# First cross attention: key work interleaved with the attention over groups of four heads

## Time and profile before

| | |
|---|---|
| median of three runs | 5288.71 us |
| profiled execution, its time and span | 5287.98 us, span 5286.3 us |
| mean granted TensorE clock of the profiled execution | 0.89 |
| first load of the stage issued, first load of the next stage issued | 214.79 us, 1838.82 us |
| stretch 425 to 628 us: busy PE, DVE, ACT, POOL of 203 us | 157.22, 131.81, 109.84, 15.42 us; clock 0.84 |
| stretch 606 to 631 us (one group): PE, DVE, ACT of 25 us | 22.85, 16.85, 15.51 us; clock 1.00 |
| exponential 128x512 | 595 ns, in pairs 1.08 us |
| VectorE maximum of 1024 columns, of 561 columns | 1225 ns, 732 ns |
| VectorE add of 256 f32 columns from PSUM; ScalarE square of 256 | 425 ns; 411 ns |
| values product of one tile (eight matmul records) | 0.64 us |
| GpSimd multiply of 1024 f32 columns | 2359 ns |

### The profile page before, as it was taken

The page is one execution under the profiler, slowest core; times in us unless marked ns, Lnnn a source line. Parts: engine busy times, 40 slices in busy tenths (PEclk is TensorE's granted clock), DMA queues, the critical chain, the costliest instruction groups (busy, mean ns, idle before and its releaser), DMA issues. The chain is left out here.

```text
span 5286.3 us, 77514 instructions
## 1 busy us (share of the span) xinstructions
PE 4314.7 (82%) x26055; PEld 2894.4 (55%) x26055; DVE 3235.6 (61%) x6188; ACT 2605.7 (49%) x4743; POOL 722.1 (14%) x601
## 2 busy tenths in 40 slices
PE   7567877877877756940579999999999999999899
PEld 4333333333333344620247878777777778778744
DVE  4466666666666552234866666666666666666575
ACT  4346455455455421100246666666666666666400
POOL 0011011011001042033041111121212111110000
PEclk9778878878877878975689999999999999999899
DMA  0000000000000024743000000000000000000000
GB/s 22 19 7 8 1 8 8 1 7 8 4 5 4 31 114 136 210 133 118 0 25 1 7 7 1 13 1 14 1 13 1 14 1 13 1 1 1 7 0 16
DMA packets 92791, 129.75 MB, mean 25 GB/s; under 512 B 13848, under 2 KB 79680, under 8 KB 91072
## 3 DMA queue, kind: packets, MB, share of 16 engines
q1 hardware_dynamic: 83200, 99.79, 6.1%
q0 software_dynamic: 9216, 25.18, 1.4%
HBM read 91.90 MB, written 33.03 MB: 24 GB/s over the span
## 5 line engine op out<-in xcount | busy, mean ns | idle before, releaser
L2205 PE MATMUL xb_pS<-xb_qe,xb_eT 128*128 128x256 f32 x3328 | 847.2, 385 | 34.6 <-ACT xb_qe L2045 22.4
L2282 PEld LDWEIGHTS xb_pV<-xb_eK,xb_sc 128*128 128x128 f32 x6656 | 780.0, 192 | 54.8 <-issue 43.5
L2282 PE MATMUL xb_pV<-xb_eK,xb_sc 128*128 128x129 f32 x6656 | 781.4, 276 | 4.0 <-ACT xb_sc L2124 4.0
L2066 ACT ACTIVATE xb_sc<-xb_pS,xb_rk 128x256 f32<-128x256 f32 x1536 | 638.7, 473 | 209.9 <-PE xb_pS L2205 189.1
L2205 PEld LDWEIGHTS xb_pS<-xb_qe,xb_eT 128*128 128x128 f32 x3328 | 590.6, 192 | 152.0 <-issue 55.2
L898 ACT ACTIVATE xa_probs<-xa_pS 128x512 f32<-128x512 f32 x832 | 451.4, 595 | 267.4 <-PE xa_pS L1016 263.3
L2012 DVE TENSOR_TENSOR xb_sc<-xb_sc,xb_pM 128x1664 f32<-128x1664 f32 x256 | 471.7, 1884 | 106.2 <-PE xb_pM L2303 104.9
L2189 PE MATMUL xb_pS<-xbw_wk,xb_eT 128*128 128x512 f32 x832 | 419.2, 595 | 5.2 <-ACT xb_sq L2051 5.2
L2124 ACT ACTIVATE xb_sc<-xb_sc 128x1664 f32<-128x1664 f32 x256 | 407.7, 1593 | 29.7 <-DVE xb_sc L2012 29.6
L799 DVE TENSOR_REDUCE xa_mpart<-xa_pM 128x1 f32<-128x1024 f32 x256 | 313.5, 1225 | 170.7 <-PE xa_pM L997 160.0
L1937 DVE TENSOR_REDUCE xb_kss<-xb_sq 128x4 f32<-128x512 f32 x416 | 283.9, 684 | 212.9 <-ACT xb_sq L2051 202.9
(11 more groups left out here) (454 smaller groups left out, 6139.2 us busy)
## 6 DMA issues: line engine op xcount, KB each, us to landing
exp_wa<-in_moe_w13T SPq DMA_DIRECT2D x64, 352.0 KB, 3.3
expert_in<-route_zeros SPq DMA_DIRECT2D x4, 2048.0 KB, 14.2
exp_xs<-expert_in SPq DMA_DIRECT2D x64, 128.0 KB, 2.4
exp_wb<-in_moe_w2T SPq DMA_DIRECT2D x64, 128.0 KB, 2.2
expert_out<-exp_yo SPq DMA_DIRECT2D x64, 128.0 KB, 2.1
xb_eT<-in_ctxT SPq DMA_DIRECT2D x8, 800.5 KB, 4.4
xa_eT<-in_ctxT SPq DMA_DIRECT2D x24, 256.0 KB, 2.7
xb_eK<-in_ctx_rows SPq DMA_DIRECT2D x8, 768.0 KB
```

Of the source, the lines that this page charges most:

```text
L2066: ins = nc.scalar.activation(dst, src, ACT.Copy, scale=r)
L2205: last = pe.matmul(pS[:, at_, (kt % 2) * S:(kt % 2) * S + S], eT[:, epar, kt * P:kt * P + P], qe[:, par, :], start=True, stop=True)
L2282: last = pe.matmul(pV[:, t, 0:HD + 1], sc[:, sp_, kt, t * P:(t + 1) * P], eK[:, par, kt, 0:HD + 1], start=kt == 0, stop=kt == KT - 1)
```

```diff
-                        if g * UNITS + u >= 2:
-                            pe.wait_ge(probs_ready, n - 1)
-                        for a in range(2):
-                            i = 2 * (u % 2) + a
-                            last = pe.matmul(pS[:, u % 2, a * S:(a + 1) * S], kT[:, g * G + i, kt * P:kt * P + P], qTs[:, g % 2, i, :],
+                def scores(n, g, kt):
+                    if not (isinstance(n, int) and n == 0 and kt == 0):
+                        pe.wait_ge(probs_ready, n * KT + kt)
+                    for i in range(G):
+                        last = pe.matmul(pS[:, i // 2, (i % 2) * S:(i % 2 + 1) * S], kT[:, g, i, kt * P:kt * P + P], qTs[:, g % 2, i, :],
...
+                def steps(b, more):                       # TensorE
                     for g in range(NGR):
...
+                        n = b * NGR + g
+                        gn = (g + 1) % NGR
                         for kt in range(KT):
...
+                            if kt < KT - 1:
+                                scores(n, g, kt + 1)
+                            elif more or g < 3:
+                                pe.wait_ge(t_drained, event(b, g, "S", more))
+                                scores(n + 1, gn, 0)
+                            if x == "O":
+                                outputs(n - 1, at)
+                            elif x and x[0] == "T":
+                                key_columns(n + 2, (g + 2) % NGR, int(x[1]), at)
+                            elif x and x[0] == "F":
+                                last_keys(gn, int(x[1]), at)
+                            elif x == "S":
+                                shifted(n + 1, gn, at)
...
+                            if 1 <= kt <= FILLS and (more or g < 3):
+                                fill(n + 1, gn, kt - 1, 0)
+                            if kt < NJ and (more or g < 1):
+                                project(n + 3, (g + 3) % NGR, kt, (b * 32 + 32 if g == 0 else b * 32 + 64))
+                            if 1 <= kt <= FILLS and (more or g < 3):
+                                fill(n + 1, gn, kt - 1, 1)
+                            values(n, g, kt)
...
+                        for kt in range(KT):              # ScalarE
...
+                            act.wait_ge(s_filled, n * KT + (kt + 1))
+                            if not (first(b) and g == 0 and kt < 2):
+                                act.wait_ge(pv_done, n * KT + (kt - 1))
+                            nc.scalar.activation(probs[:, (g * KT + kt) % 2, :], pS[:, :, :].rearrange("p a n -> p (a n)"), ACT.Exp,
+                                                 scale=SCALE).then_inc(probs_ready, 1)
+                            if kt == 0 and not (first(b) and g == 0):
+                                act.wait_ge(pv_done, n * KT)
+                                nc.scalar.activation(ysb[:, :], pY[:, :], ACT.Copy).then_inc(y_copied, 1)
+                            if kt < NJ and (more or g < 1):
+                                take_values(n + 3, (g + 3) % NGR, kt)
+                            if kt == NJ and (more or g < 1):
+                                squares(n + 3)
+                            if x and x[0] == "T":
+                                key_columns((g + 2) % NGR, int(x[1]), at)
...
+                            if x == "S":
+                                shifted((g + 1) % NGR, at)
+                            if kt == 12 and (more or g < 1):
+                                first_third(n + 3)
...
+                            if x == "O":                  # VectorE
+                                combine((g - 1) % NGR, at)
+                            if kt < NJ and (more or g < 1):
+                                take_keys(n + 3, (g + 3) % NGR, kt)
+                            if 1 <= kt <= FILLS and (more or g < 3):
+                                maximum(n + 1, kt - 1)
+                            if kt == NJ + 1 and (more or g < 1):
+                                sum_keys(n + 3)
...
+                            if kt == 11 and (more or g < 1):
+                                split_keys(n + 3, event(b, g, "T6", more))
...
+                def norm_keys(m):                         # GpSimd
+                    pool.wait_ge(summed, m + 1)
+                    chain.link(nc.gpsimd.tensor_tensor(kv[:, :], kv[:, :], eps[:, :], ALU.add))
+                    chain.link(nc.gpsimd.tensor_tensor(kr[:, :], kv[:, :], k.minus_half[:, 0:KT * G], ALU.pow))
+                    pool.wait_ge(kw_ready, m + 1)
+                    chain.link(nc.gpsimd.tensor_tensor(fl(kw[:, :, :, :]), fl(kw[:, :, :, :]), bcast(kr[:, :], HD), ALU.mult))
+                    nc.gpsimd.tensor_tensor(kw[:, :, :, :], kw[:, :, :, :], b13[:, :, :].unsqueeze(2).to_broadcast([P, KT, G, HD]),
+                                            ALU.add).then_inc(z_ready, 1)
```

More of the change, by code:

```diff
@@ L550, in cross_attention_0, with first, events, count @@
     PAD = 32
-    UNITS = KT * 2
-    HALF = 1024
+    CH = 4
+    NJ = (KT + CH - 1) // CH
+    NA = 8 * P
     FILLS = G * TB
-    assert LAST <= DROW and DROW + DCA <= P
+    SMALL = 15
+    assert LAST <= DROW and DROW + DCA <= P and KT == 13 and NGR == 4
+    BASE = 6 + 2 * 7 + 3
+    def first(b):
+        return isinstance(b, int) and b == 0
+    def events(b, g, more):
+        out = {} if first(b) and g == 0 else {0: "O"}
+        if more or g < 2:
+            out.update({i + 1: f"T{i}" for i in range(7)})
+        if more or g < 3:
+            out.update({8: "F0", 9: "F1", 11: "S"})
+        if g == 0:
+            out.update({} if first(b) else {10: "Y", 12: "W"})
+        elif more:
+            out.update({1: {10: "X", 12: "J"}, 2: {10: "C0", 12: "C1"}, 3: {10: "C2", 12: "C3"}}[g])
+        return [out[i] if i in out else None for i in range(KT)]
+    def count(b, g, more):
+        return len([x for x in events(b, g, more) if x])
+    FIRST = sum(count(0, g, True) for g in range(NGR))
+    EACH = sum(count(1, g, True) for g in range(NGR))
+    def event(b, g, what, more):
+        n = sum(count(b, i, more) for i in range(g)) + [x for x in events(b, g, more) if x].index(what) + 1
+        return BASE + n if first(b) else b * EACH + (BASE + FIRST - EACH + n)
+    LASTEVENT = BASE + FIRST + (B - 2) * EACH + sum(count(B - 1, g, False) for g in range(NGR))
     with Scope(nc, "xa") as s:
@@ L605, in cross_attention_0, with sequences @@
+        def sequences(eng, steps):
+            steps(0, True)
+            with eng.Fori(1, B - 1) as b:
+                steps(b, True)
+            steps(B - 1, False)
         with nc.Block() as block:
@@ L615, in _ @@
                 sp.dma_start(wdca[:, :], wdcad).then_inc(weights, 16)
[L616 to L624, removed]
+                rows(bq[:, :], bqd)
+                rows(bo[:, :], bod)
+                rows(bkv[:, :], bkvd)
+                rows(bv[:, 0, :], bkvd)
+                rows(bv[:, 1, :], bdcad)
+                rows(qnw[:, :], qnwd)
+                rows(qnb[:, :], qnbd)
+                for t in range(KT - 1):
+                    rows(w13[:, t, :], knwd)
+                    rows(b13[:, t, :], knbd)
+                for dst, main, dca in ((btail[:, :], bkvd, bdcad), (w13[:, KT - 1, :], knwd, dwd), (b13[:, KT - 1, :], knbd, dbd)):
                     rows(dst, main, 0, DROW)
                     rows(dst, dca, DROW, P)
[L627 to L636, removed]
+                sp.wait_ge(prepared, 1)
+                keys(0)
+                with sp.Fori(1, B) as b:
+                    sp.wait_ge(j_filled, b * (NGR * NJ))
+                    keys(b)
+            LOADS = 11 + 2 * (KT - 1) + 6
             @block.gpsimd
@@ L659, in _ @@
[L659 to L671, removed]
+                fl = lambda a: a.rearrange("p n h d -> p (n h) d")
@@ new lines, in _ @@
+                pool.wait_ge(centred, 1)
+                row_root(0)
+                norm_queries(0)
+                for m in range(3):
+                    weigh(m)
+                    norm_keys(m)
+                    third(m)
+                def steps(b, more):
+                    chain.restart()
+                    for g in range(NGR):
+                        m = b * NGR + (g + 3)
+                        if g == 1 and more:
+                            row_root(b + 1)
+                        if g == 2 and more:
+                            norm_queries(b + 1)
+                        if more or g < 1:
+                            weigh(m)
+                            norm_keys(m)
+                            third(m)
@@ L673, in _ @@
+                sequences(pool, steps)
             @block.vector
@@ new lines, in _ @@
+                row_norm(0)
+                take_queries(2)
+                sum_queries()
+                for j in range(NJ):
+                    take_keys(0, 0, j)
+                sum_keys(0)
+                split_queries(0, 0, 12)
+                split_queries(0, 12, 16)
+                for i in range(NGR):
```

(128 more changed lines are left out.)

655 lines of the change are left out of this document (310 added, 345 removed).

## The result

| | before | after |
|---|---|---|
| median | 5289.09 us (5288.56 to 5289.58) | 5400.74 us (5387.71 to 5405.05) |
| ratio to before | | 1.0205, 95% interval 1.0193 to 1.0218 |
| span of the profiled execution | 5286.3 us | 5394.4 us |
| first load of the stage to first load of the next | 214.79 to 1838.82: 1624.0 us | 217.64 to 1946.51: 1728.9 us |
| one sequence to the next | 194.6 us | 204.8 us |

The change added 111.7 us to the medians. The spans of the two profiled executions differ by 108.1 us and the stage alone by 104.8, so nearly all of it lies in this stage; the other 3 us passed before its first load, which was issued that much later.

A forecast was written before the change was run, and what follows sets the result against it. Took a serial chain per tile of keys to bound the first cross attention: 146 us to the first exponential, 28 groups of 47.8 = 1338, last sequence 136, end 10: 1630 against 1624.0; forecast 5300 us, range 5190 to 5400.

The forecast's parts named there:

- Key work and exponential form one serial chain per tile: First cross attention: 5.4 us in each of tiles 1 to 3, 3.2 in tiles 4 to 7, 4.2 in tile 0.
- A group of 47.8 us: 45.4 and about 2 us for TensorE's clock: Attention groups: 45.4 us at full clock, about 2 us more for a granted clock of 0.68; 28 groups make 1338.
- Slower, and not faster: Whole kernel: slower 0.50, faster 0.41, same 0.09; the stage 1630 us against 1624.0, 6 us more, rounded up.
- First exponential 146 us into the stage: Start of the stage: 146 us to the first exponential, for later loads, a third power of GpSimd and first maxima.
- A last sequence of 136 us and 10 at the end: End of the stage: last sequence 136 us because it makes no keys, then 10 us.
- One exponential of 1024 columns: Each tile: the next tile's scores wait for this tile's exponential of 1024 columns, 1.0 us.
- The other side was 5228 us if TensorE's clock held: Strongest way to a faster kernel: TensorE holds full clock, 45.4 us a group gives 5228 us; faster 0.41.

## Why the prediction had the mechanism right, the side in part by luck, and the size too small

The change laid the key work of a sequence under its attention, and made the kernel 111.7 us slower (5289.09 to 5400.74 us). The forecast was 5300 us, 11 us slower; the measured time lies 0.7 us beyond the upper end of its range of 5190 to 5400. **The main cause is the order of calls on TensorE.** Every tile of keys is a chain: exponential, scores of the next tile, transposes, projection, taking of keys and values, copy of the transposed keys, and then the next exponential. Keys and attention stand side by side in the code and still run one after the other. With only the transposes and the projection issued ahead of the next scores, the kernel took 5064.7 us, 336 us less and below the kernel before; with only the transposes ahead, 5179.6 us. ScalarE's own order is part of the same chain, as it copies the keys before it takes the next exponential; no run moved that, so what it alone is worth stays open.

A sequence has four groups and a group 13 tiles, counted from zero; 28 groups stand ahead of the last sequence. Set against the kernel before, the 105 us of the stage lie in three places. From the first load to the first exponential it took 174.3 us in place of 146.0. The 28 groups from there to the last sequence took 1412.0 us in place of 1362.2. The last sequence and the end took 142.6 us in place of 115.9.

- *Key work and exponential form one serial chain per tile.* Right. The prediction gave 5.4 us for each of tiles 1 to 3, 3.2 for tiles 4 to 7 and 4.2 for tile 0, though its own pieces add up to 5.2 and 3.0. At full clock the trace shows 5.14 for tiles 1 and 2, 4.76 for tile 3, 3.08 for tiles 4 to 6, 2.43 for tile 7 and 4.08 for tile 0. With every tile at its quickest a group would take 42.5 us (forecast 45.4 at full clock). The quietest groups took about 45 us, where the kernel before spent 194.6/4 = 48.7 on attention, keys and queries.
- *A group of 47.8 us: 45.4 and about 2 us for TensorE's clock.* This is the step that failed. The 28 groups took 50.4 us each, 74 us in all more than forecast. The clock's term held (an estimated 2.6 us a group, from the tiles 1 to 7 that took longer than their quickest and had a clock of 0.50 to 0.77). The missing term is the query work, which the prediction did not price in the loop: with the queries of the first sequence used for all, the 28 groups took 1300.3 us, 112 less, and the kernel 5282.6 us, 118 less. Over the 28 groups tiles 10 and 11 took 84 us more than at their quickest, tile 0 64 us; without the query work it was 6 and 35. In the second group the row normalization on VectorE took 3.86 us for two operations that take 0.74 alone, because GpSimd passed over the keys just then, and tile 10 became 7.3 us in place of 2.5. In the third group the split of the queries stood ahead of the last maxima in VectorE's order and met the same passes of GpSimd, and tile 11 became 9.8 us in place of 3.1. With GpSimd's power on the keys replaced by a subtraction, its passes came earlier, missed both, tile 11 fell to 6.7 us, and the kernel took 5343.1 us, 58 us less.
- *Slower, and not faster.* The side was in part luck. Without the query work, which was not priced, a group took 46.4 us where the prediction had 47.8, and the whole stage 1615.1 us, less than the 1624.0 of the kernel before. So the work that the prediction did price leads to the other side; groups priced 1.4 us too long stood in for part of the term that was left out.
- *First exponential 146 us into the stage.* Measured 174.3, 28 us more, while the kernel before needed 146.0. The prediction gave part of it to GpSimd's three powers. They are not it: without them it took 173.3 us, and 173.3 as well with transposes and projection moved ahead, where they are kept. That the start hangs on the same kind of chain, projection, taking and copying of three groups of keys in turn, is a reading of the timeline that no run tested.
- *A last sequence of 136 us and 10 at the end.* 129.3 and 13.2. With 174.3 and 1412.0 ahead of them they make up the 1728.9 us of the stage, to 0.1.
- *One exponential of 1024 columns.* The prediction had its serial cost inside the chain but not as a choice of its own. With two halves of 512 and all else kept the kernel took 5286.6 us, 114 us less and the same as before. With the transposes and the projection moved ahead as well the halves were worth 38 us more (5027.0 us). The effects overlap, so the gains do not add up, and each of three (order, halves, queries left out) alone takes away the loss. The order is called the cause since it is the largest and the only one that makes the overlap happen: the key tiles stay at 5.0 to 5.14 us in the other two.
- *The other side was 5228 us if TensorE's clock held.* It did not: the clock was 0.85 from 800 to 1400 us. But the clock is not what made the change slower than the kernel before, which had 0.83:
```profile
425.00:1592.00 1167.00, 895.17 (x6744) 429.22 (x6744) 747.08 (x1471) 629.78 (x996) 92.45 (x54) 0.83 0.02 6
```
  With the order mended it was 0.93, without any other change to the work, and the 72 us that the slow tiles 1 to 7 had cost in the 28 groups became 8.

## What to carry to other kernels

When work is put between the steps of a pipeline, write down for each engine what stands between a wait and the operation that others need. What does not depend on the wait belongs ahead of it: two calls issued before the wait on the exponential in place of after it were worth 336 us. A forecast by such a chain can hit most tiles within 5% and still miss the sum, if work that comes only once in a sequence isn't priced; walk the events one by one. To tell a low clock from a wait, compare tiles that do the same work: here the quickest of a kind ran at a clock of 1.00, and the slower ones gave the price of the clock without a run of their own.

## What was not expected of the hardware

- VectorE's row normalization (256 f32 columns, one input from SBUF) had a median of 1764 ns in the kernel after and 411 ns in the kernel before. Around 873 us the two operations and GpSimd's two passes go in pairs: the first operation ended at 873.94 us, the first pass at 873.79; the second operation at 875.96, the second pass at 875.81. So each waited for the pass beside it, and was not slowed evenly. The Trainium skill, page "SBUF — State Buffer", section "Who interferes with whom", says that an instruction of VectorE in a two-port mode and one of GpSimd exclude each other for the length of a whole instruction; the trace agrees with that, though it does not show the mode.
- GpSimd's power took 8.68 us for 52 columns, as the line through 0.70 us for 2 columns and 2.91 for 16 had said (8.6). It did not hold VectorE up: around 926 us two casts and a subtraction under it took 0.25 us each and 0.36 us, the same as with the power replaced by a subtraction. The passes over 832 columns did.
- At the start of a loop iteration TensorE paused with nothing to wait for. Timeline of TensorE in the kernel after:
```profile
987.77 1.03 PE L1184 MATMUL xa_pS<-xa_qTs,xa_kT 98*128 98x256 bf16 x4 [2.67 <-issue]
...
991.13 0.90 PE L1203 MATMUL xa_pT<-keep_ident,xa_ysb 128*128 128x128 f32 x3 [2.12 <-issue]
```
  and in the kernel before:
```profile
473.45 3.69 PE L955 MATMUL xa_pM<-xa_wkv,xa_eT 128*128 128x512 f32 x8 [2.34 <-issue]
```
  These two pauses, 4.8 us together, lie in tile 0 of the first group. That tile took 4.1 us in the first pass of the loop and 9.6 to 10.0 in the five that follow a jump back; with the query work left out it took 6.7 to 7.9 in those five, so the pauses are not all of it. The Trainium skill, page "Runtime: NRT & Kernel Launch", section "Instruction fetch mechanics", says that a taken branch to code that isn't at hand makes the engine wait for a fetch; the gaps stand where that would put them, but no run here takes the loop away.
